# A recommendation tower on one core: one-hot compares with a gapped, odd-rowed input

### What is the reference?

```python
def reference(r_dense, ids, tbl_0, ..., tbl_25, W_top1, b_top1, W_top2, b_top2, W_top3):
    # r_dense 2048x128, ids 2048x26, tables 1000 to 125000 rows x 128, all f32 / int32
    e = jnp.stack([tbl_0[ids[:, 0]], ..., tbl_25[ids[:, 25]]], axis=1)
    T = jnp.concatenate([r_dense[:, None, :], e], axis=1)            # 2048 x 27 x 128
    Z = jnp.einsum('bnd,bmd->bnm', T, T)
    z = Z[:, iu0, iu1]                                               # upper triangle, 351 products
    h = jnp.concatenate([z, r_dense], axis=1)                        # 479 wide
    h = jnp.maximum(h @ W_top1 + b_top1, 0.0)                        # 512
    h = jnp.maximum(h @ W_top2 + b_top2, 0.0)                        # 256
    return h @ W_top3
```

### What does the change do?

The ids of a unit were two rows of 256 numbers. Now the host lays a unit out as 3 rows of 171 numbers (513, the last one padding), each row 173 numbers after the one before; a unit with one field is 3 rows of 86 at a distance of 87. A compare reads the three gapped rows and writes one run of 513 (or 258). The one-hot tile is turned accordingly: a chunk's two fields now stand side by side in a run of 514. After each half, the drain that raised the semaphore is gone, and the fourth compare raises it.

```diff
+ROWS_OF = 3
+def unit_sizes(fields):
+    size = -(-(256 * fields) // ROWS_OF) * ROWS_OF
+    return size, size // ROWS_OF, size // ROWS_OF + 1 + size // ROWS_OF % 2
...
-        ids_all = sb("ids_all", [P, NO, BS], I32)
-        onehot = sb("onehot", [P, RING, UNIT, CHUNKS, BS], F32R)
+        ids_all = sb("ids_all", [P, ids_t.shape[1]], I32)
+        onehot = sb("onehot", [P, RING, CHUNKS, UNIT * BS + 2], F32R)
...
                             mm = eng.matmul(bank(use)[:, 0:BS], part[:, f, half * HC + c, :],
-                                            onehot[:, u % RING, f % UNIT, half * HC + c, :],
+                                            onehot[:, u % RING, half * HC + c, f % UNIT * BS:(f % UNIT + 1) * BS],
...
-                first, last = i // 2 * UNIT, LAST_OF_UNIT[u][1]
-                eng.wait_ge(ids_all_loaded[0 if last < IDS_PARTS[0].stop else 1], 16 * (n + 1))
+                size, row, step = unit_sizes(LAST_OF_UNIT[u][1] + 1 - i // 2 * UNIT)
+                at = i // 2 * PAIR
+                indices = ids_all[:, at:at + ROWS_OF * step].rearrange("p (r s) -> p r s", s=step)[:, :, 0:row]
+                eng.wait_ge(ids_all_loaded[0 if at < IDS_PARTS[0].stop else 1], 16 * (n + 1))
...
                 for c in range(half * HC, (half + 1) * HC):
-                    eng.tensor_scalar(onehot[:, u % RING, 0:last + 1 - first, c, :], ids_all[:, first:last + 1, :],
-                                      row_number[:, c:c + 1], None, ALU.is_equal)
-                eng.drain().then_inc(onehot_ready, 1)
+                    mm = eng.tensor_scalar(onehot[:, u % RING, c, 0:size].rearrange("p (r s) -> p r s", s=row), indices,
+                                           row_number[:, c:c + 1], None, ALU.is_equal)
+                mm.then_inc(onehot_ready, 1)
```

More of the change, by code:

```diff
@@ L63, in dlrm_tower @@
     UNIT, RING = 2, 2
-    IDS_PARTS = (slice(0, 2 * UNIT), slice(2 * UNIT, NO))
+    PAIR = ROWS_OF * unit_sizes(UNIT)[2]
+    IDS_PARTS = (slice(0, 2 * PAIR), slice(2 * PAIR, ids_t.shape[1]))
+    assert BS == 256
     STAGES = 3
@@ L241, in load_ids @@
                 part = IDS_PARTS[k]
-                eng.dma_start(ids_all[:, part, :].rearrange("p f b -> p (f b)"),
-                              ids_t[n:n + 1, part.start * BS:part.stop * BS]
-                              .broadcast_to([P, (part.stop - part.start) * BS])).then_inc(ids_all_loaded[k], 16)
+                eng.dma_start(ids_all[:, part], ids_t[n:n + 1, part].broadcast_to([P, part.stop - part.start]))\
+                   .then_inc(ids_all_loaded[k], 16)
             def load_unit(f):
@@ L275, in _ @@
             for n in range(NB - 1):
-                eng.wait_ge(onehot_ready, 2 * (UNITS_BEFORE[n] + IDS_PARTS[0].stop // UNIT))
+                eng.wait_ge(onehot_ready, 2 * (UNITS_BEFORE[n] + IDS_PARTS[0].stop // PAIR))
                 load_ids(n + 1, 0)
@@ L759 @@
         laid_tables[:, k] = padded.reshape(P, CHUNKS, P)
+    laid_units = np.zeros((blocks, ROWS_OF * sum(unit_sizes(min(2, max(ONEHOTS) - f))[2]
+                                                 for f in range(0, max(ONEHOTS), 2))), np.int32)
+    for n in range(blocks):
+        for f in range(0, ONEHOTS[n], 2):
+            fields_of = onehot[f:min(f + 2, ONEHOTS[n])]
+            size, row, step = unit_sizes(len(fields_of))
+            unit = np.zeros(size, np.int32)
+            unit[:256 * len(fields_of)] = given["ids"][n * 256:(n + 1) * 256, fields_of].T.reshape(-1)
+            rows = np.zeros((ROWS_OF, step), np.int32)
+            rows[:, :row] = unit.reshape(ROWS_OF, row)
+            at = f // 2 * ROWS_OF * unit_sizes(2)[2]
+            laid_units[n, at:at + ROWS_OF * step] = rows.reshape(-1)
     laid = {
@@ L763 @@
         "ids": given["ids"][:, gathered].reshape(batch // P, P, len(gathered)).transpose(1, 0, 2),
-        "ids_t": given["ids"][:, onehot].reshape(blocks, batch // blocks, len(onehot)).transpose(0, 2, 1)
-                                        .reshape(blocks, -1),
+        "ids_t": laid_units,
         "tables": laid_tables,
```

### What did one profiled run look like?

One profiled execution on the slowest core, in us unless ns is written; L12 is line 12 of the kernel. 1 busy time (PEld: TensorE's weight loads), 2 busy tenths in 40 slices (PEclk: granted clock), 3 DMA queues, 4 the chain that ended last, 5 costly groups with the idle time before them and its releaser, 6 DMA issues.

```text
span 412.2 us, 7810 instructions
## 1 busy us (share of the span) xinstructions
PE 369.6 (90%) x2948; PEld 352.8 (86%) x2948; DVE 208.8 (51%) x490; ACT 178.5 (43%) x390; POOL 296.4 (72%) x291
## 2 busy tenths in 40 slices
PE   0849568899999999999999999999999999999966
PEld 0838458799989998999989998999889998999945
DVE  5756922573518662593429461785248361832210
ACT  3432431633544452644454353544364354445512
POOL 6777877777777777777777777777777777773420
PEclk9979957999999999999999999999999999999989
DMA  7963413242223413251223313251224323221110
GB/s 243 328 220 117 146 49 106 54 151 79 54 76 85 147 51 82 61 173 46 68 73 115 117 46 86 69 166 45 71 71 125 101 57 80 64 53 33 20 21 0
DMA packets 22848, 38.64 MB, mean 94 GB/s; under 512 B 7269, under 2 KB 14655, under 8 KB 22813
## 3 DMA queue, kind: packets, MB, share of 16 engines
q0 software_dynamic: 9536, 18.29, 16.6%
q1 hardware_dynamic: 13276, 19.86, 15.2%
HBM read 35.02 MB, written 0.01 MB: 85 GB/s over the span
## 4 chain that ended last, share of the span: by engine, by line
POOL 64%; issue 19%; PE 11%; DMA 3%; SPq 1%; ACT 1%; DVE 0%; ACTq 0%; POOLq 0%
POOL rows L320 63%; PE layer L355 4%; PE gram_ps L370 2%; DMA rows<-in_table,gather_ids 1%; PE layer L387 1%; PE layer L389 1%; SPq L226 1%; PE layer L388 1%; DMA pairs<-gram 1%; PE layer L423 1%; PE turned L342 1%; POOL pairs L226 1%; DMA pairs<-rows 1%; DMA gather_ids<-in_ids 0%; ACT gram L518 0%
## 5 line engine op out<-in xcount | busy, mean ns | idle before, releaser
L320 POOL DMA_INDIRECT rows<-in_table,gather_ids x276 | 288.6, 1046 | 85.3 <-issue 83.2
L355 PE MATMUL layer<-onehot,table_hi 128*128 128x256 f32 x560 | 139.1, 289 | 11.5 <-DVE table_lo L667 10.8
L355 PE MATMUL layer<-onehot,table_lo 128*128 128x256 f32 x560 | 136.0, 283 | 0.0
L609 DVE TENSOR_SCALAR onehot<-ids_all,row_number 128x512 fp32r<-128x512 int32 (+1 forms) x312 | 125.6, 464 | 17.7 <-PE layer L355 8.8
L370 PE MATMUL gram_ps<-fieldsT 128*122 128x104 f32 x1024 | 123.0, 276 | 5.3 <-ACT gram L518 3.9
L370 PEld LDWEIGHTS gram_ps<-fieldsT 128*122 128x122 f32 x1024 | 118.6, 193 | 10.0 <-ACT gram L518 5.1
L355 PEld LDWEIGHTS layer<-onehot,table_hi 128*128 128x128 f32 x560 | 107.5, 192 | 11.6 <-issue 10.8
L355 PEld LDWEIGHTS layer<-onehot,table_lo 128*128 128x128 f32 x560 | 107.5, 192 | 0.0
L518 ACT ACTIVATE gram<-gram_ps 26x208 f32<-26x208 f32 x180 | 60.7, 337 | 63.6 <-PE gram_ps L370 37.3
L490 ACT ACTIVATE fieldsT<-layer 128x256 f32<-128x256 f32 x70 | 44.7, 638 | 74.7 <-PE layer L355 74.4
L342 PE MATMUL turned<-ident,rows 128*128 128x128 f32 x276 | 48.8, 284 | 18.6 <-DMA rows<-in_table,gather_ids 17.7
(11 more groups left out here) (40 smaller groups left out, 173.4 us busy)
## 6 DMA issues: line engine op xcount, KB each, us to landing
ids_all<-in_ids_t SPq DMA_DIRECT2D x8, 640.0 KB
rows<-in_table,gather_ids POOLq DMA_INDIRECT x276, 2.6
ids_all<-in_ids_t SPq DMA_DIRECT2D x8, 512.0 KB
gram<-in_tables SPq DMA_DIRECT2D x7, 512.0 KB, 6.4
denseT<-in_dense SPq DMA_DIRECT2D x8, 128.0 KB, 2.4
h<-in_tables SPq DMA_DIRECT2D x2, 512.0 KB, 7.0
h<-in_w SPq DMA_DIRECT2D x4, 256.0 KB, 3.1
pairs<-gram SPq DMA_DIRECT2D x15, 39.0 KB
```

The source lines that it names most:

```text
L320: eng.indirect_dma_start(rows[:, h, f, :], None, gather_tables[f], bass.IndirectOffsetOnAxis(ap=gather_ids[:, n * TB + h, f:f + 1], axis=0))\
L355: mm = eng.matmul(bank(use)[:, 0:BS], part[:, f, half * HC + c, :], onehot[:, u % RING, f % UNIT, half * HC + c, :], start=(half == 0 and ...
L609: eng.tensor_scalar(onehot[:, u % RING, 0:last + 1 - first, c, :], ids_all[:, first:last + 1, :], row_number[:, c:c + 1], None, ALU.is_equal)
```

### How long did it take before?

| what | value |
|---|---|
| median of 3 runs | 413.27 us (412.56 to 415.26) |
| the profiled execution | 413.91 us |
| its span | 412.2 us, mean granted clock 0.97 |
| TensorE matmul busy | 369.6 us (90%) |
| VectorE busy | 208.8 us (51%) |
| GpSimd busy | 296.4 us (72%) |
| the 312 one-hot compares on VectorE | 125.6 us, 464 ns each |

### What was expected?

GpSimd's gathers were taken to bound the start, TensorE nearly all from about 70 us. Gains of 4, 3 and 2 us, against about 1 us waits for one-hots in some blocks, net about 8: 405 us, range 398 to 414.

### What happened to the run time?

Slower: a run takes 1.3% more time than it did.

| | before | after |
|---|---|---|
| median | 413.71 us (412.56 to 415.26, 4 runs) | 419.54 us (418.18 to 420.79, 4 runs) |
| ratio | | 1.0129, 95% interval 1.0094 to 1.0164 |
| profiled execution, its span | 413.91 us, 412.2 us | 420.13 us, 418.5 us |
| VectorE busy | 208.8 us | 268.4 us |
| GpSimd busy | 296.4 us | 275.9 us |

The account below looks back on a forecast made before the run.

Parts of the forecast that it names:

- the compares ran at a doubled rate and held GpSimd, and odd rows end both: VectorE's compares, 484 ns for 512 elements, hold something GpSimd needs; odd, gapped rows end this, so gathers drop about 0.1 us.
- that mostly fits: One-hot stretch: 51 us more compares on VectorE mostly fit its 20 us idle per block; TensorE waits about 1 us in some blocks.
- The rival that the prediction held strongest: One-hot stretch becomes bound by VectorE: 2 us lost in each of seven blocks, 422 us; chance of slower 0.16.
- the likeliest case: Whole kernel: net about 8 us less, 405 us; chance 0.62 of faster by over 1%.
- 4 us at the start: Before the first full stretch, to about 70 us: faster gathers take 4 us off the start.
- 3 in TensorE's small gaps: After the start: TensorE can win back perhaps 3 us of its small gaps.
- 2 in the last block: Last block: TensorE can win back perhaps 2 us.
- 46 gathers x 0.1 us: Before the first full stretch: some 46 gathers, each about 0.1 us shorter, make 4.6 us, taken as 4.
- removing the drains is worth little: VectorE, after each half's compares: taking the drains away changes the time little; no size given.

### Why was the prediction wrong?

Forecast were 405 us and a gain of about 8; measured was a loss of 1.3%, 419.5 us against 413.7. The main cause: a compare of 512 or 513 numbers now follows the last in 0.66 us in place of 0.42, and at this single rate VectorE no longer finishes the one-hots of units 2 and 3 in time. (The ring holds two units; units 0 and 1 of a block are made during the block before, units 2 and 3 only within its one-hot stretch.) TensorE waits about 1.3 us for them in each of seven blocks, 8.9 us in all, more than the faster gathers bring. With half of these late compares left out, and all else of the change kept, that wait was gone and the kernel took 409.7 us.

- **Right: the compares ran at a doubled rate and held GpSimd, and odd rows end both.** A gather fell from 1046 to 972 ns and the last one ended at 354.8 us instead of 375.4. A compare of 513 numbers follows the last in 0.66 us (two halves in 5.25 us), one of 512 took 0.42 (four in 1.68 us). With 2 even rows of 256 and the rest of the change, the mean compare of a full unit was back at 485 ns, where it is 735 with odd rows, and gathers at 1054. The Trainium skill's page "VectorE: DVE Perf Modes", section "What auto-detection actually checks", gives the faster mode to a single source and a destination in SBUF whose outermost dimensions are both even, or equal; if the tile's one run is counted as it lies in memory, 3 rows against 513 are neither and 2 against 512 are even, and the traces agree in both cases.
- **Wrong, the step that turned the sign: "that mostly fits".** The prediction set the 51 us that it added to the full units' compares (60.2 by the trace, 105.1 to 165.3) against VectorE's idle time over a whole block, about 20 us, and allowed about 1 us of waiting in all. But VectorE can't use that idle time: in the stretch of the grams (200 to 215 us) it is busy 4.73 of 15 us, since it has already filled the ring of two units; unit 2 can start only once TensorE has left unit 0. From then on two units stand in line, and a half of 2.62 us in place of 1.86 to 2.0 makes them late. The wait was 1.1 to 1.3 us in all seven blocks: 8.9 us, where about 1 was set down. The rival that the prediction held strongest, a one-hot stretch bound by VectorE with 2 us lost in each of seven blocks and 422 us, was this very mechanism, and nearer in size than the likeliest case. That a larger ring would take the wait away was not tried.
- **Mis-sized: what the faster gathers bring.** Forecast were 4 us at the start, 3 in TensorE's small gaps and 2 in the last block. With half of the late compares left out, the span was 4.3 us shorter than before, by one traced execution of each: 0.8 up to the copy of the first block's results, 2.7 over the next five blocks, 0.8 from there on. So the small gaps were sized about rightly, and the start and the end were not. Little more was there to win in the blocks: the five had taken 227.3 us with TensorE busy 223.3. GpSimd headed the chain of waits there, with TensorE close behind: with 2 even rows and the drains kept, at almost the same time, TensorE heads it (60%, GpSimd 14%). At the start the term was 46 gathers x 0.1 us. The gather that opens the first full stretch landed at 67.36 us instead of 69.92, only 2.6 us sooner, since early gathers were still held in part. The longest, from 11.89 to 14.26 us, stands beside the two-input operations that make the tables' low parts (11.09 to 13.44 us). TensorE then gave back 1.4: its 32 one-hot matmuls took 5.15 us in place of 3.79, at a granted clock of 0.73 in place of 1.00 (its levels are 1.2 and 2.4 GHz). Why is not shown: from 50 to 65 us it had been busy 10.0 of 15 us in both kernels, at a granted clock of 0.96 after and 0.61 before. It had also begun its first matmul 1.8 us later (12.6 against 10.8), behind longer compares; what that cost is not shown.
- **Wrong: "removing the drains is worth little".** At the single rate it won 7 us: with the drains put back the changed kernel took 426.5 us. At the doubled rate it cost 6: the kernel before without its drains took 419.8 us against 414.1. So the price of each part hangs on the other: odd rows cost 3% with the drains kept (426.5 us), and without drains little (419.5 us, where 2 even rows took 417.5).
- **The layout itself is free.** With 2 even rows and drains, what is left of the change is the gapped ids and the one-run tile: 414.9 us, ratio 1.0023 (0.9997 to 1.0049).

### What carries over to other kernels?

Idle time of an engine counts only where its buffers let it work ahead: size a slower producer within the stretch that consumes its output, from the moment at which a slot comes free, not over the whole period. Before freeing an engine that heads the chain of waits, ask how far behind it the next one lies: here TensorE was busy 223.3 of the 227.3 us of five blocks, and 2.7 us could be won. And take the parts of a change one by one: here one part's price depended on whether the other was there.

### What did the hardware show unexpectedly?

An explicit drain on VectorE, about 0.19 us of idle each, made the kernel faster where doubled compares stand back to back: 414.1 us with the drains and 419.8 without. In one place, at 76 to 81 us where the second block's units 2 and 3 begin, each of the three kernels with doubled compares and no drains held a gather through eight of them (3.63, 3.64 and 4.05 us beside about 3.22 us of compares); with drains it took 2.36 us in the kernel before, and 2.16 with 2 even rows in the new layout. The Trainium skill's page "SBUF — State Buffer", section "Who interferes with whom", says that a VectorE instruction in a two-port mode and GpSimd exclude each other for a whole instruction, whoever is first. The gathers held beside doubled compares, and not beside the odd ones, agree with that; but it speaks of single instructions, while these gathers stood through eight. Not every one did: from 84 to 345 us no gather beside a run of eight took over 1.31 us in the kernel before without its drains, though 4.0 of the 5.7 us that this cost fell there. What decides whether a gather stands through a run, and how the drains act in those blocks, was not found.
